# Inverse square roots moved from GpSimd to VectorE, and gathered into shared groups, in a cross-attention stage on Trainium2

## The chip, the cores and the metric

The kernel runs on one core of one Trainium2 chip. The metric is the device time of one execution, in microseconds. The trace is one profiled execution; its times are counted from the first instruction.

## What is computed

The kernel is a two-layer Perceiver block on a latent array of 4 x 128 rows of 512. Each layer has a cross-attention to a context of 4 x 2048 rows of 512, a self- or local attention and a feed-forward part. The change touches only the first cross-attention. Cut to what matters there (LN is a layer norm over 512 columns with learned gain and bias, rms is a root-mean-square norm over the 64 columns of a head):

```
c  = LN(context)            # 4 x 2048 x 512, beside it the 128 latent rows: 2176 rows a batch
k, v = c @ Wkv              # 16 heads of 64
q  = latents @ Wq
q  = q / max(rms(q), 1e-8) * g_q
k  = k / max(rms(k), 1e-8) * g_k
out = softmax(q k^T / 8 + mask) v
x  = x + out @ Wout + b
```

Two kinds of inverse square root are needed of every context row: 1/sqrt(var + 1e-5) for its layer norm (one number a row), and 1/rms for each of its 16 key heads.

## The kernel before

The stage is `cross0_attend`. Its work is cut into 16 units `u` (4 batches x 4 groups of 4 heads) of 17 tiles of 128 context rows (16 tiles of context, 1 of latents), so 272 tiles. One list of steps `n` from -8 to 300 is written out by hand, and every engine runs through the same steps in order, each with its own part:

- TensorE (`pe`) in step n: `project(n)` (12 matmuls that give keys and values of tile n as high and low bf16 parts), then `turn` (transposes of normalised keys) and `context` (transposes of normalised context rows) where the tables name them, then `values` and `scores` of tiles 27 and 25 steps back, then `maximum` (a matmul whose result gives the row maxima of a later softmax).
- ScalarE (`act`): copies keys (`kraw`), squares (`sq`) and values (`v`) out of PSUM, then the high halves of turned keys and of context, then the exponent and its high half (`a_phi`).
- GpSimd (`pool`): the inverse roots (`key_root`, `context_root`), the low half `a_plo` of the exponent (L602), a mask block (L550), the low half of a context piece (L577).
- VectorE (`dve`) in step n: low half of the values (L681), low half of turned keys (L701), the maximum (L723), the key norm (`key_norm`, L695), the sum of squares (`key_sum`, L688), the context norm (L712) and context statistics (L706, L707).

A unit's keys are handled in five parts `j`: four of 4 tiles (16 numbers a row), and the last tile (4 numbers). Part j has its sum of squares in step e = 17u + 3, 7, 11, 15, 16. Its norm is in step e+1. It is turned on TensorE in steps e+3 and e+4 for j < 4, and in step e+4 for j = 4. The wait of `turn` is `pe.wait_ge(kn_ready, G + 1)` with G = 5u + j, ahead of the transposes L798 and, TensorE being in order, of everything after them. Context of the next batch is prepared between: its statistics at offsets 1, 2, 5, 5 of a unit, its root at 9, its norm at 10 to 14, its four transposes at 16, 17, 21, 22; the first piece of batch 1 is 8 steps later, and batch 0 is done in the steps -8 to 10, ahead of and among the first projections.

The function `rsqrt` (L56 to L62) stands in the file but nothing calls it before the change. The roots are powers on GpSimd:

```
step(pool.tensor_scalar(rn[:, key_part(j)], ms[:, key_part(j)], DH0 * 1e-16, None, ALU.max))
pool.tensor_tensor(rn[:, key_part(j)], rn[:, key_part(j)], power[:, key_part(j)], ALU.pow).then_inc(kroot_done, 1)
```

`step` lets the engine wait until the instruction just issued has finished.

Of the kernel before, what the change touches and what calls it, by code (L numbers as in the profile page):

```python
# [7 lines left out]
F32 = mybir.dt.float32  # L8
# [3 lines left out]
ALU = mybir.AluOpType  # L12
# [3 lines left out]
P = 128  # L16
# [85 lines left out]
H0, DH0 = 16, 64  # L102
# [187 lines left out]
def cross0_attend(nc, t, keep, sb, sem):  # L290
# [24 lines left out]
    ms = sb("a0_ms", [P, 20], F32)  # L315
    rn = sb("a0_rn", [P, 20], F32)
    rstd = sb("a0_rstd", [P, 4], F32)
    power = sb("a0_power", [P, 20], F32)
# [29 lines left out]
    stat_done, kroot_done, xroot_done = sem("a0_stat_d"), sem("a0_kroot"), sem("a0_xroot")  # L348
    pool_step = sem("a0_pool")
# [18 lines left out]
    for u in range(UNITS):  # L368
        for j in range(5):
            e = NT0 * u + min(4 * j + 3, NT0 - 1)  # L370
            k_sum[e].append((u, j))
            k_norm[e + 1].append((u, j))
            if j < 4:
                for pr in range(2):
                    k_turn[e + 3 + pr].append((u, j, pr))
                for h in range(4):
                    k_max[e + 5 + h].append((u, j, h))
            else:
                k_turn[e + 4].append((u, j, 0))
                k_max[e + 7].append((u, j, 0))  # L380
# [3 lines left out]
    for b in range(B):  # L384
        for j in range(4):
            at = 4 * j - 6 if b == 0 else NT0 * (4 * (b - 1) + j)
            late = b == 1 and j == 0
            for i in range(4):
                ln_stat[at - 2 + i // 2 if b == 0 else at + ((9, 10, 13, 13) if late else (1, 2, 5, 5))[i]]\
                    .append((b, j, i))  # L390
                ln_norm[at if b == 0 else at + ((18, 21, 21, 22) if late else (10, 13, 13, 14))[i]].append((b, j, i))
                ln_turn[at + 1 + i if b == 0 else at + ((25, 26, 29, 30) if late else (16, 17, 21, 22))[i]]\
                    .append((b, j, i))
            ln_rstd[at if b == 0 else at + (17 if late else 9)].append((b, j))
            if b:
                mask_block[NT0 * (4 * b - 1) + 4 * j + 12].append((b, j))
# [35 lines left out]

    def key_part(j):

        return slice(0, 16) if j < 4 else slice(16, 20)

    with nc.Block() as block:

        @block.sync
        def _(sp):  # L440
# [74 lines left out]
            sp.wait_ge(zero_done, 2)  # L515
# [28 lines left out]
        def _(pool):  # L544
# [8 lines left out]
            step = Steps(pool, pool_step)  # L553

            def key_root(u, j):
                G = 5 * u + j
                pool.wait_ge(ss_done, G + 1)
                if G:
                    pool.wait_ge(kn_ready, G)
                step(pool.tensor_scalar(rn[:, key_part(j)], ms[:, key_part(j)], DH0 * 1e-16, None, ALU.max))  # L560
                pool.tensor_tensor(rn[:, key_part(j)], rn[:, key_part(j)], power[:, key_part(j)], ALU.pow)\  # L561
                    .then_inc(kroot_done, 1)

            def context_root(b, j):
                n = 4 * b + j
                pool.wait_ge(stat_done, 4 * n + 4)
                if n:
                    pool.wait_ge(xn_ready, 4 * n)
                step(pool.tensor_scalar(rstd[:], mv[:, n % 2, :, 1], 1e-5, None, ALU.add))
                pool.tensor_tensor(rstd[:], rstd[:], power[:, 0:4], ALU.pow).then_inc(xroot_done, 1)  # L570

# [7 lines left out]
            pool.memset(power[:], -0.5).then_inc(zero_done, 1)  # L579
            pool.memset(q_low[:], 0.0).then_inc(zero_done, 1)  # L580
            pool.wait_ge(zero_done, 2)
            pool.memset(v[:, :, :, DH0:DH0 + 1], 1.0).then_inc(ones_ready, 1)
            for n in range(FIRST, 0):
                for b, j in ln_rstd[n]:
                    context_root(b, j)
                for b, j, c in ln_turn[n]:
                    context_low(b, j, c)
# [4 lines left out]
            for n in range(LAST):  # L592
                for u, j in k_norm[n]:
                    key_root(u, j)
                for b, j in ln_rstd[n]:
                    context_root(b, j)
# [77 lines left out]
        def _(dve):  # L674
# [9 lines left out]
            def key_sum(u, j):  # L684
                G = 5 * u + j
                if G:
                    dve.wait_ge(kroot_done, G)
# [4 lines left out]
            def key_norm(u, j):  # L692
                dve.wait_ge(kroot_done, 5 * u + j + 1)
                kr = kraw[:, (5 * u + j) % 3, 0:size[j], :].rearrange("p i (h d) -> p (i h) d", d=DH0)
                dve.scalar_tensor_tensor(kr, kr, DH0 ** 0.5, per_head(rn[:, key_part(j)], 4 * size[j], DH0),  # L695
                                         ALU.mult, ALU.mult).then_inc(kn_ready, 1)
# [6 lines left out]
            def context_stat(b, j, i):  # L703
                n = 4 * b + j
                dve.wait_ge(ctx_in[n % 2], 16 * (n // 2 + 1))
                step(dve.bn_stats(st[:, i, :], xn[:, n % 2, i, :]))  # L706
                dve.bn_aggr(mv[:, n % 2, i, :], st[:, i, :]).then_inc(stat_done, 1)  # L707

            def context_norm(b, j, i):
                n = 4 * b + j  # L710
                dve.wait_ge(xroot_done, n + 1)
                dve.tensor_scalar(xn[:, n % 2, i, :], xn[:, n % 2, i, :], mv[:, n % 2, i, 0:1],  # L712
                                  rstd[:, i:i + 1], ALU.subtract, ALU.mult).then_inc(xn_ready, 1)
# [31 lines left out]
            for n in range(FIRST, LAST):  # L745
# [9 lines left out]
                for u, j in k_norm[n]:  # L755
                    key_norm(u, j)
# [2056 lines left out]
```

## Time and profile before

| what | value |
|---|---|
| median of 3 runs | 2681.82 us (2673.37 to 2688.54) |
| the profiled execution, its own time | 2673.37 us |
| its span in the trace | 2671.6 us |
| TensorE busy over the span | 88% |
| VectorE, ScalarE, GpSimd busy | 62%, 60%, 42% |
| the stage `cross0_attend` | from about 94 to 1284 us |

Busy time says how much an engine does, and not that others wait for it. The question for each row is which engine the others wait for in the stage of the change. A line of the timeline has start, duration, engine, source line, operation, output <- inputs, count, and in brackets the idle time before it with what ended it. Matmuls are pipelined: a 128x512 one is shown with 0.38 us, and the next starts 0.22 us after it.

### The profile page before, as it was taken

The page shows a single profiled execution, that of the slowest core. Times are in us where ns is not written, and L with a number is a line of the kernel's source. Part 1 is how long each engine was busy: PE and PEld are TensorE (multiplying, and loading weights), DVE is VectorE, ACT ScalarE, POOL GpSimd, SP SyncE. Part 2 cuts the span into 40 slices and gives each one's busy share as a digit, 9 for nine tenths or more (in the row PEclk, how much of TensorE's full clock was granted, in tenths as well). Part 3 has the DMA queues.
Part 4 walks back from the last instruction along what each step waited for, and adds up shares of the span by engine and source line. Part 5 has one row for each costly group of instructions (what it writes and reads, how often), then busy time and mean ns, then how long its engine had stood idle before and what let it go on. Part 6 is the DMA issues. An engine that isn't in the chain of part 4 may idle for free. (4 is left out here: it accounts for less than half of the span.)

```text
span 2671.6 us, 57444 instructions
## 1 busy us (share of the span) xinstructions
PE 2347.0 (88%) x21892; PEld 1526.2 (57%) x22210; DVE 1645.9 (62%) x3086; ACT 1592.9 (60%) x2934; POOL 1115.5 (42%) x896
## 2 busy tenths in 40 slices
PE   5389999999999999998688699995799899996885
PEld 2245666666666665655345477773567676774442
DVE  4466666666666655554146399995777777763126
ACT  3246666666666666666225288984477777777103
POOL 2345666556755675446100000003466666656000
PEclk9599999999999999999889799997999999997887
DMA  4322233223322231111352479994533434221302
GB/s 129 96 73 78 67 112 91 71 71 115 91 71 69 83 89 39 38 39 34 115 206 70 155 283 364 363 337 169 165 116 117 125 116 130 86 87 53 106 0 81
DMA packets 256291, 314.10 MB, mean 118 GB/s; under 512 B 71425, under 2 KB 182913, under 8 KB 255121
## 3 DMA queue, kind: packets, MB, share of 16 engines
q1 hardware_dynamic: 252064, 302.28, 35.4%
q10 hardware_dynamic: 3312, 6.03, 0.6%
q8 instruction: 177, 2.90, 0.5%
q0 software_dynamic: 640, 2.10, 0.3%
q14 instruction: 98, 0.80, 0.1%
HBM read 226.56 MB, written 48.10 MB: 103 GB/s over the span
## 5 line engine op out<-in xcount | busy, mean ns | idle before, releaser
L602 POOL TENSOR_TENSOR a_plo<-a_p,a_phi 128x512 bf16<-128x512 f32 x272 | 331.1, 1218 | 406.0 <-ACT a_phi L658 403.8
L788 PE MATMUL ps<-w_lo,a_xhi 128*128 128x512 bf16 x1078 | 409.7, 380 | 2.0 <-issue 0.2
L787 PE MATMUL ps<-w_hi,a_xhi 128*128 128x512 bf16 x1054 | 400.5, 380 | 2.6
L789 PE MATMUL ps<-w_hi,a_xlo 128*128 128x512 bf16 x1039 | 394.7, 380 | 0.5
L1937 POOL TENSOR_TENSOR a_plo<-a_p,a_phi 128x512 bf16<-128x512 f32 x256 | 303.1, 1184 | 179.9 <-ACT a_phi L1974 175.1
L624 ACT ACTIVATE a_kraw<-ps 128x256 f32<-128x256 f32 x272 | 104.2, 383 | 381.3 <-PE ps L789 378.7
L681 DVE TENSOR_TENSOR a_v<-ps,a_v 128x256 bf16<-128x256 f32 x272 | 114.7, 422 | 327.7 <-ACT a_v L626 327.5
L2069 DVE CUSTOM_DVE_ANT_0 a_junk<-ps,a_biasrow 128x512 bf16<-128x512 f32 x256 | 176.2, 688 | 115.6 <-PE ps L2184 88.1
L1969 ACT ACTIVATE a_p<-ps,a_mcol 128x512 f32<-128x512 f32 x256 | 174.9, 683 | 93.7 <-PE ps L2202 87.1
L561 POOL TENSOR_TENSOR a_rn<-a_rn,a_power 128x16 f32<-128x16 f32 (+1 forms) x80 | 204.0, 2550 | 6.6
L695 DVE SCALAR_TENSOR_TENSOR a_kraw<-a_kraw,a_rn 128x1024 f32<-128x1024 f32 (+1 forms) x80 | 129.7, 1621 | 92.7 <-POOL a_rn L561 92.7
L789 PEld LDWEIGHTS ps<-w_hi,a_xlo 128*128 128x128 bf16 x1088 | 106.7, 98 | 129.2 <-issue 1.4
L723 DVE CUSTOM_DVE_ANT_0 a_junk<-ps,a_mrow 128x512 bf16<-128x512 f32 x256 | 174.6, 682 | 9.4 <-PE ps L819 4.9
L2167 PE MATMUL ps<-a_whi,a_chi 128*128 128x128 bf16 x1024 | 178.0, 219 | 0.0
L2167 PE MATMUL ps<-a_wlo,a_chi 128*128 128x128 bf16 x1024 | 178.0, 219 | 0.0
L2167 PE MATMUL ps<-a_whi,a_clo 128*128 128x128 bf16 x1024 | 178.0, 219 | 0.0
L654 ACT ACTIVATE a_p<-ps,a_mcol 128x512 f32<-128x512 f32 x256 | 175.4, 685 | 2.9 <-PE ps L839 1.0
L788 PEld LDWEIGHTS ps<-w_lo,a_xhi 128*128 128x128 bf16 x1088 | 106.7, 98 | 122.8 <-issue 1.1
L658 ACT ACTIVATE a_phi<-a_p 128x512 bf16<-128x512 f32 x272 | 171.2, 630 | 8.6
L1974 ACT ACTIVATE a_phi<-a_p 128x512 bf16<-128x512 f32 x256 | 161.2, 630 | 8.1
L787 PEld LDWEIGHTS ps<-w_hi,a_xhi 128*128 128x128 bf16 x1088 | 106.8, 98 | 97.7 <-issue 1.1
L838 PE MATMUL ps<-a_qboth,a_ks 128*128 128x128 bf16 x1088 | 150.6, 219 | 5.5 <-DVE a_d L733 1.0
(433 smaller groups left out, 6743.4 us busy)
## 6 DMA issues: line engine op xcount, KB each, us to landing
e_wst<-in_L_ffn_W SPq DMA_DIRECT2D x46, 2048.0 KB, 10.3
a_xn<-in_ctx SPq DMA_DIRECT2D x16, 1024.0 KB, 5.6
a_ks<-a_khi SPq DMA_DIRECT2D x256, 64.0 KB, 2.0
a_ks<-a_klo SPq DMA_DIRECT2D x256, 64.0 KB, 2.0
a_ct<-in_ctxT SPq DMA_DIRECT2D x16, 1024.0 KB, 5.9
a_ks<-k1h_d SPq DMA_DIRECT2D x128, 128.0 KB, 2.5
k1h_d<-a_khi SPq DMA_DIRECT2D x64, 128.0 KB, 2.0
k1l_d<-a_klo SPq DMA_DIRECT2D x64, 128.0 KB, 1.7
```

The source lines that it names most:

```text
L561: pool.tensor_tensor(rn[:, key_part(j)], rn[:, key_part(j)], power[:, key_part(j)], ALU.pow)\
L602: pool.tensor_tensor(p_lo[:, m % 3, :], p32[:, m % 2, :], p_hi[:, m % 3, :], ALU.subtract)\
L654: act.activation(p32[:, m % 2, :], ps[:, m % 2, :], ACT.Exp, **bias).then_inc(exp_done, 1)
L658: act.activation(p_hi[:, m % 3, :], p32[:, m % 2, :], ACT.Copy).then_inc(phi_done, 1)
L723: dve.tensor_tensor_reduce(junk[:], ps[:, bank_m(x), :], mrow[:, j * 512:(j + 1) * 512], 1.0, -3e38, ALU.add, ALU.max, mx[:, h, j:j + 1]). ...
L787: pe.matmul(out, x_hi[:, c, tile], w_hi[:, c, g, :], start=(c == 0), stop=False)
L788: pe.matmul(out, x_hi[:, c, tile], w_lo[:, c, g, :], start=False, stop=False)
L789: last = pe.matmul(out, x_lo[:, c, tile], w_hi[:, c, g, :], start=False, stop=(c == C - 1))
L1937: pool.tensor_tensor(p_lo[:, m % 3, :], p32[:, m % 2, :], p_hi[:, m % 3, :], ALU.subtract)\
L1969: act.activation(p32[:, m % 2, :], ps[:, m % 2, :], ACT.Exp, bias=mcol[:, u // 4, s:s + 1])\
L2069: dve.tensor_tensor_reduce(junk[:], ps[:, bank_m(x), :], biasrow[:, u // 4 % 2, j * 512:(j + 1) * 512], 1.0, -3e38, ALU.add, ALU.max, mx[: ...
L2167: last = pe.matmul(ps[:, VP, i * P:(i + 1) * P], x[:, b % 2, c, tile], w[:, 1, c, quad], start=(c == 0 and k == 0), stop=(c == C - 1 and k ...
```

## The change

The inverse roots leave GpSimd. On VectorE a new function `roots(n)` takes the place of `key_norm`: it clamps the sums of all key parts that are due in step n, adds 1e-5 to the context variances if they are due, runs the function `rsqrt` once over the span of columns from the first to the last of these parts, and then multiplies the keys. `rsqrt` is one integer-typed tensor_scalar and three rounds of three instructions, each followed by a wait for its end:

```
step(dve.tensor_scalar(y.bitcast(I32), x.bitcast(I32), -0.5, float(0x5F3759DF), ALU.mult, ALU.add))
for _ in range(3):
    step(dve.scalar_tensor_tensor(half, y, -0.5, y, ALU.mult, ALU.mult))
    step(dve.tensor_tensor(half, half, x, ALU.mult))
    step(dve.scalar_tensor_tensor(y, half, 1.5, y, ALU.add, ALU.mult))
```

So that parts share a group, the norm of part j = 3 goes from step e+1 = 17u+16 to step 17(u+1), where the norm of part j = 4 already is, and the root of the context from offset 9 to offset 8, where the norm of part j = 1 is. The steps in which keys are turned stay. The key multiply becomes a tensor_tensor, and the waits between VectorE and GpSimd for roots go.

```diff
--- before.py
+++ after.py
@@ -312,10 +312,9 @@
     v = sb("a0_v", [P, VR, 4, VW], BF16)
     kraw = sb("a0_kraw", [P, 3, 4, 256], F32)
     sq = sb("a0_sq", [P, 2, 4, 256], F32)
-    ms = sb("a0_ms", [P, 20], F32)
-    rn = sb("a0_rn", [P, 20], F32)
-    rstd = sb("a0_rstd", [P, 4], F32)
-    power = sb("a0_power", [P, 20], F32)
+    ms = sb("a0_ms", [P, 24], F32)
+    rn = sb("a0_rn", [P, 24], F32)
+    rh = sb("a0_rh", [P, 24], F32)
     q_both = sb("a0_qboth", [P, 3, 4, P], BF16)
     q_low = sb("a0_qlow", [P, 3, 4, P], BF16)
     p32 = sb("a0_p32", [P, 2, 512], F32)
@@ -345,8 +344,6 @@
     xhi_done, xlo_done = sem("a0_xhi_d"), sem("a0_xlo_d")
     proj_mm, vhi_done, vlo_done = sem("a0_proj"), sem("a0_vhi"), sem("a0_vlo")
     ss_done, kn_ready = sem("a0_ss_d"), sem("a0_kn")
-    stat_done, kroot_done, xroot_done = sem("a0_stat_d"), sem("a0_kroot"), sem("a0_xroot")
-    pool_step = sem("a0_pool")
     kt_tp, kthi_done, ktlo_done = sem("a0_kt_tp"), sem("a0_kthi"), sem("a0_ktlo")
     zero_done, ones_ready = sem("a0_zero"), sem("a0_ones")
     mcol_ready, mrow_ready = sem("a0_mcol_r"), sem("a0_mrow_r")
@@ -369,7 +366,7 @@
         for j in range(5):
             e = NT0 * u + min(4 * j + 3, NT0 - 1)
             k_sum[e].append((u, j))
-            k_norm[e + 1].append((u, j))
+            k_norm[NT0 * (u + 1) if j >= 3 else e + 1].append((u, j))
             if j < 4:
                 for pr in range(2):
                     k_turn[e + 3 + pr].append((u, j, pr))
@@ -391,7 +388,7 @@
                 ln_norm[at if b == 0 else at + ((18, 21, 21, 22) if late else (10, 13, 13, 14))[i]].append((b, j, i))
                 ln_turn[at + 1 + i if b == 0 else at + ((25, 26, 29, 30) if late else (16, 17, 21, 22))[i]]\
                     .append((b, j, i))
-            ln_rstd[at if b == 0 else at + (17 if late else 9)].append((b, j))
+            ln_rstd[at if b == 0 else at + (17 if late else 8)].append((b, j))
             if b:
                 mask_block[NT0 * (4 * b - 1) + 4 * j + 12].append((b, j))
 
@@ -430,9 +427,11 @@
     def max_index(u, j, h):
         return NT0 * u + 4 * j + h
 
+    CTX = slice(16, 20)
+
     def key_part(j):
 
-        return slice(0, 16) if j < 4 else slice(16, 20)
+        return slice(0, 16) if j < 4 else slice(20, 24)
 
     with nc.Block() as block:
 
@@ -512,7 +511,7 @@
             latents(0)
             mask_row(0)
             load(0, 2)
-            sp.wait_ge(zero_done, 2)
+            sp.wait_ge(zero_done, 1)
             queries(0)
             queries(1)
             load(0, 3)
@@ -550,25 +549,6 @@
                 pool.tensor_scalar(mrow[:, cols], mrow8[:, cols], 1.0, BIG, ALU.subtract, ALU.mult)\
                     .then_inc(mrow_ready, 1)
 
-            step = Steps(pool, pool_step)
-
-            def key_root(u, j):
-                G = 5 * u + j
-                pool.wait_ge(ss_done, G + 1)
-                if G:
-                    pool.wait_ge(kn_ready, G)
-                step(pool.tensor_scalar(rn[:, key_part(j)], ms[:, key_part(j)], DH0 * 1e-16, None, ALU.max))
-                pool.tensor_tensor(rn[:, key_part(j)], rn[:, key_part(j)], power[:, key_part(j)], ALU.pow)\
-                    .then_inc(kroot_done, 1)
-
-            def context_root(b, j):
-                n = 4 * b + j
-                pool.wait_ge(stat_done, 4 * n + 4)
-                if n:
-                    pool.wait_ge(xn_ready, 4 * n)
-                step(pool.tensor_scalar(rstd[:], mv[:, n % 2, :, 1], 1e-5, None, ALU.add))
-                pool.tensor_tensor(rstd[:], rstd[:], power[:, 0:4], ALU.pow).then_inc(xroot_done, 1)
-
             def context_low(b, j, c):
                 x = 16 * b + 4 * j + c
                 pool.wait_ge(xhi_done, x + 1)
@@ -576,13 +556,9 @@
                 hi, lo = (x_hi[:, c, cols], x_lo[:, c, cols]) if b == 0 else (xs_hi[:, x % 2, :], xs_lo[:, x % 2, :])
                 pool.tensor_tensor(lo, xf[:, x % 2, :], hi, ALU.subtract).then_inc(xlo_done, 1)
 
-            pool.memset(power[:], -0.5).then_inc(zero_done, 1)
             pool.memset(q_low[:], 0.0).then_inc(zero_done, 1)
-            pool.wait_ge(zero_done, 2)
             pool.memset(v[:, :, :, DH0:DH0 + 1], 1.0).then_inc(ones_ready, 1)
             for n in range(FIRST, 0):
-                for b, j in ln_rstd[n]:
-                    context_root(b, j)
                 for b, j, c in ln_turn[n]:
                     context_low(b, j, c)
             pool.wait_ge(vec_in, 48)
@@ -590,10 +566,6 @@
             for j in range(4):
                 mask(0, j)
             for n in range(LAST):
-                for u, j in k_norm[n]:
-                    key_root(u, j)
-                for b, j in ln_rstd[n]:
-                    context_root(b, j)
                 m = n - LAG
                 if 0 <= m < N:
                     pool.wait_ge(phi_done, m + 1)
@@ -683,17 +655,26 @@
 
             def key_sum(u, j):
                 G = 5 * u + j
-                if G:
-                    dve.wait_ge(kroot_done, G)
                 dve.tensor_reduce(ms[:, key_part(j)], sq[:, G % 2, 0:size[j], :].rearrange("p i (h d) -> p (i h) d", d=DH0),
                                   AX.X, ALU.add).then_inc(ss_done, 1)
                 dve.wait_ge(ss_done, G + 1)
 
-            def key_norm(u, j):
-                dve.wait_ge(kroot_done, 5 * u + j + 1)
-                kr = kraw[:, (5 * u + j) % 3, 0:size[j], :].rearrange("p i (h d) -> p (i h) d", d=DH0)
-                dve.scalar_tensor_tensor(kr, kr, DH0 ** 0.5, per_head(rn[:, key_part(j)], 4 * size[j], DH0),
-                                         ALU.mult, ALU.mult).then_inc(kn_ready, 1)
+            def roots(n):
+
+                parts = []
+                for u, j in k_norm[n]:
+                    parts.append(key_part(j))
+                    step(dve.tensor_scalar(ms[:, key_part(j)], ms[:, key_part(j)], 1.0 / DH0, 1e-16, ALU.mult, ALU.max))
+                for b, j in ln_rstd[n]:
+                    parts.append(CTX)
+                    step(dve.tensor_scalar(ms[:, CTX], mv[:, (4 * b + j) % 2, :, 1], 1e-5, None, ALU.add))
+                if parts:
+                    span = slice(min(p.start for p in parts), max(p.stop for p in parts))
+                    rsqrt(dve, step, rn[:, span], rh[:, span], ms[:, span])
+                for u, j in k_norm[n]:
+                    kr = kraw[:, (5 * u + j) % 3, 0:size[j], :].rearrange("p i (h d) -> p (i h) d", d=DH0)
+                    dve.tensor_tensor(kr, kr, per_head(rn[:, key_part(j)], 4 * size[j], DH0), ALU.mult)\
+                       .then_inc(kn_ready, 1)
 
             def key_low(u, j, pr):
                 dve.wait_ge(kthi_done, turn_index(u, j, pr) + 1)
@@ -704,13 +685,12 @@
                 n = 4 * b + j
                 dve.wait_ge(ctx_in[n % 2], 16 * (n // 2 + 1))
                 step(dve.bn_stats(st[:, i, :], xn[:, n % 2, i, :]))
-                dve.bn_aggr(mv[:, n % 2, i, :], st[:, i, :]).then_inc(stat_done, 1)
+                step(dve.bn_aggr(mv[:, n % 2, i, :], st[:, i, :]))
 
             def context_norm(b, j, i):
                 n = 4 * b + j
-                dve.wait_ge(xroot_done, n + 1)
                 dve.tensor_scalar(xn[:, n % 2, i, :], xn[:, n % 2, i, :], mv[:, n % 2, i, 0:1],
-                                  rstd[:, i:i + 1], ALU.subtract, ALU.mult).then_inc(xn_ready, 1)
+                                  rn[:, 16 + i:17 + i], ALU.subtract, ALU.mult).then_inc(xn_ready, 1)
 
             def maximum(u, j, h):
                 x = max_index(u, j, h)
@@ -752,8 +732,7 @@
                     key_low(u, j, pr)
                 for u, j, h in k_max[n]:
                     maximum(u, j, h)
-                for u, j in k_norm[n]:
-                    key_norm(u, j)
+                roots(n)
                 for u, j in k_sum[n]:
                     key_sum(u, j)
                 for b, j, i in ln_norm[n]:
```

## Rows read from the trace of the kernel before

**Rows 1.** The page, part 1: busy time by engine over the span.
```profile
PE 2347.0 (88%) x21892; PEld 1526.2 (57%) x22210; DVE 1645.9 (62%) x3086; ACT 1592.9 (60%) x2934; POOL 1115.5 (42%) x896
```

**Rows 2.** Windows: one stretch of the steady part, with the granted clock.
```profile
400.00:600.00 200.00, 198.25 (x1751) 121.65 (x1783) 126.42 (x251) 131.05 (x286) 122.74 (x97) 1.00 0.28 77
```

**Rows 3.** Waits of TensorE, first from 200 to 1236 us, then over the stage.
```profile
PE ps L823 <- DVE a_mx L723: 0.8, 1, 0.8
...
PE ps L806 <- DVE a_xn L712: 35.8, 3, 26.7
```

**Rows 4.** Groups of instructions by line, 94 to 1285 us.
```profile
L695 DVE SCALAR_TENSOR_TENSOR a_kraw<-a_kraw,a_rn 128x1024 f32<-128x1024 f32 x64 | 116.2, 1816 | 71.0 <-POOL a_rn L561 71.0
L712 DVE TENSOR_SCALAR a_xn<-a_xn,a_mv,a_rstd 128x512 f32<-128x512 f32 x64 | 50.6, 820 | 11.5 <-POOL a_rstd L570 11.5
...
L561 POOL TENSOR_TENSOR a_rn<-a_rn,a_power 128x16 f32<-128x16 f32 x64 | 187.4, 2929 | 5.3
```

**Rows 5.** Timeline of VectorE over the end of one unit.
```profile
607.29 1.23 DVE L695 SCALAR_TENSOR_TENSOR a_kraw<-a_kraw,a_rn 128x1024 f32<-128x1024 f32 x1 [0.68 <-POOL a_rn L561]
...
610.18 0.69 DVE L723 CUSTOM_DVE_ANT_0 a_junk<-ps,a_mrow 128x512 bf16<-128x512 f32 x1
610.80 0.08 DVE L723 DVE_READ_ACCUMULATOR2_ANT a_mx<- 128x1 f32 x1
```

**Rows 6.** Timeline of TensorE over the same stretch.
```profile
609.77 0.38 PE L819 MATMUL ps<-a_ks,a_qboth 128*128 128x512 bf16 x1
609.98 0.38 PE L787 MATMUL ps<-w_hi,a_xhi 128*128 128x512 bf16 x1
...
612.57 0.60 PE L798 MATMUL ps<-identf,a_kraw 128*128 128x128 f32 x4
...
616.84 0.60 PE L798 MATMUL ps<-identf,a_kraw 128*128 128x128 f32 x4
```

**Rows 7.** Short and like-shaped VectorE instructions elsewhere, by line.
```profile
L1564 DVE SCALAR_TENSOR_TENSOR e_delta<-e_delta,e_e 128x16 f32<-128x16 f32 x1 | 0.2, 176 | 0.0
L1575 DVE TENSOR_TENSOR e_more<-e_more,e_cum 128x16 f32<-128x16 f32 x1 | 0.2, 176 | 0.0
...
L245 DVE TENSOR_TENSOR c_q<-c_q,c_gqk x4: 1218/1219/1224, 69.2 to 72.7; 128x1024 f32<-128x1024 f32 x4
```

**Rows 8.** Timeline: a short instruction waited for, and the next.
```profile
637.40 0.17 DVE L729 TENSOR_REDUCE a_m<-a_mx 128x4 f32<-128x20 f32 x1
637.61 0.89 DVE L733 TENSOR_SCALAR a_d<-identb,a_m 128x128 bf16<-128x128 bf16 x4
```

**Rows 9.** Timeline: key norm and GpSimd at once; durations min/median/max of L733.
```profile
661.75 2.17 DVE L695 SCALAR_TENSOR_TENSOR a_kraw<-a_kraw,a_rn 128x1024 f32<-128x1024 f32 x1 [0.91 <-POOL a_rn L561]
661.68 1.15 POOL L602 TENSOR_TENSOR a_plo<-a_p,a_phi 128x512 bf16<-128x512 f32 x1
...
L733 DVE TENSOR_SCALAR a_d<-identb,a_m x64: 241/243/648, 215.0 to 1254.9; 128x128 bf16<-128x128 bf16 x64
```

**Rows 10.** Timeline of GpSimd over the stretch of the two timelines above.
```profile
612.16 1.28 POOL L602 TENSOR_TENSOR a_plo<-a_p,a_phi 128x512 bf16<-128x512 f32 x1 [0.19 <-ACT a_phi L658]
613.40 1.16 POOL L577 TENSOR_TENSOR a_xslo<-a_xf,a_xshi 128x512 bf16<-128x512 f32 x1
```

**Rows 11.** Timeline: the end of a unit without context work.
```profile
1102.48 0.38 PE L819 MATMUL ps<-a_ks,a_qboth 128*128 128x512 bf16 x1
1105.28 0.60 PE L798 MATMUL ps<-identf,a_kraw 128*128 128x128 f32 x4
...
1103.40 0.63 ACT L658 ACTIVATE a_phi<-a_p 128x512 bf16<-128x512 f32 x1
```

**Rows 12.** Timeline of TensorE: the end of the last unit.
```profile
1240.96 0.66 PE L798 MATMUL ps<-identf,a_kraw 128*128 128x128 f32 x4 [2.83 <-DVE a_kraw L695]
```

**Rows 13.** TensorE after two idle times, with the windows' granted clock.
```profile
138.07 1.12 PE L806 MATMUL ps<-identf,a_xn 128*128 128x128 f32 x4 [4.37 <-DVE a_xn L712]
135.00:140.00 5.00, 1.93 (x7) 1.31 (x8) 4.20 (x6) 0.82 (x2) 1.36 (x2) 0.74 0.13 50
...
1897.04 0.39 PE L2184 MATMUL ps<-a_ks,a_qs 128*128 128x512 bf16 x1 [3.11 <-POOL a_v L1931]
1895.00:1900.00 5.00, 2.96 (x30) 2.02 (x31) 2.23 (x6) 1.64 (x2) 1.76 (x2) 1.00 0.96 299
```

## The prediction, made before the changed kernel ran

> **What bounds the kernel now.** I read the page first: TensorE is busy 88% of the span, VectorE 62%, GpSimd 42% [rows 1]. That is a mean over nine stages, and the change lies in one of them, so next I read windows inside that stage. From 400 to 600 us TensorE is busy 198.25 of 200 us at a granted clock of 1.00, VectorE 126, GpSimd 123 [rows 2]. Then the waits: from 200 to 1236 us TensorE waited 0.8 us in all for another engine; over the whole stage the largest is 35.8 us, before context norms at its start, one of them 26.7 us behind the first load [rows 3]. So the steady part is bound by TensorE alone. Nothing that shortens VectorE's or GpSimd's work can give time there, and anything that makes TensorE wait is lost in full. What there is to win lies in the ramp ahead of it and in the drain behind it.
>
> Groups by line show what the change aims at: 64 large key norms waited 71.0 us for GpSimd's powers of 2.93 us each, the context norms 11.5 us [rows 4]. These are waits of an engine with 37% idle time, and cost nothing by themselves.
>
> **The change part by part.**
>
> Group count. Key norms are due in 4 steps of each unit (offsets 4, 8, 12 and 17, the last with two parts): 64 groups. Batch 0's context adds 4 alone; the other 12 fall into key groups. Instructions: 68 x 10 of `rsqrt`, 80 clamps, 16 additions: 776.
>
> Price of one. A 16-column scalar_tensor_tensor or tensor_tensor takes 0.176 us [rows 7]. A waited-for instruction of 0.17 us has its successor 0.21 us after its start [rows 8], so 0.04 us for the wait, and 0.215 us a link in the chain. An ordinary group has 11 links, 2.4 us; the group at a unit's end has 12 (two clamps), 2.58 us. All 776 come to 167 us of VectorE over some 1100 us, 30 us in each 200: from 63% to about 78% busy [rows 2]. VectorE does not become the bound. (The Trainium skill, "VectorE: DVE Perf Modes", section on rules for kernel authors, says that chained VectorE instructions should be kept few and that the semaphores between them are not what costs. The two rows agree: 0.17 of each 0.21 us is the instruction.)
>
> The key multiply stays at about 1.22 us: 1.219 for a tensor_tensor of this size [rows 7], 1.23 for the old form when alone [rows 5].
>
> GpSimd loses its 64 powers of 2.93 us and the smaller ones. That frees its queue for the low halves that `values` waits for; TensorE did not wait for them in the steady part, so this is worth at most the few waits at the ends.
>
> The ordinary groups (offsets 4, 8, 12) have two steps until their keys are turned. The worst of them is offset 4, where GpSimd has a low half of the exponent and one of the context. By the working for the unit's end below, its keys are ready one link (0.215 us) earlier than 616.97, at 616.75 on that clock, and are turned one step later than there, at 616.84 [rows 6]. A margin of 0.1 us: I take no loss, and up to 1 us for each of 11 as its bound.
>
> **The moved norm.** This is where I expect the time to go. Part j = 3 was normed in step 16: 607.29 to 608.52 [rows 5]. TensorE turned it, in step 18, at 612.57, right behind the projection that began at 609.98 [rows 6]; 4 us to spare. Now its group runs in step 17, behind that step's maximum, which VectorE ends at 610.88 [rows 5] because it waits for TensorE's matmul of 609.77 [rows 6]. The chain in order:
>
> - Without anything in its way: 610.88 + 2.58 (12 links) + 1.22 (multiply of part 3, which comes before that of part 4) = 614.68. TensorE wants it at 612.57: it waits 2.1 us. Behind `turn` in its queue stand values, scores, maximum and the next projection, and nothing is idle that could take them up.
> - GpSimd is in its way. A key norm that began 0.07 us after a GpSimd low half took 2.17 us where it takes 1.23 alone, about the rest of the other's 1.15 us longer, and an instruction of 0.243 us took up to 0.648 [rows 9]. So two such instructions run one after the other. In step 17 GpSimd starts a low half at 612.16 and has the context's next, each 1.15 us alone [rows 9, 10]. Six links are done by 612.16. The seventh waits until 613.31 and ends by 613.5; the second GpSimd instruction holds until 614.7; five links make 615.75; the multiply ends at 616.97. TensorE waits 4.4 us.
> - Without context work in the step: the matmul of the maximum starts at 1102.48, and by the same 1.11 us from it (609.77 to 610.88) the group starts at 1103.6. The high half of the exponent ends at 1104.03, GpSimd holds from then to 1105.2; ten links and the multiply end at 1108.6, against 1105.28 [rows 11]. TensorE waits 3.3 us.
>
> The Trainium skill, "SBUF — State Buffer", section on who interferes with whom, says that a VectorE instruction with two SBUF inputs, or in a two-port mode, and a GpSimd instruction that reads SBUF exclude each other for a whole instruction. The key norm's 2.17 us agrees. Without that rule the sum would have the first line's 2.1 us at each unit's end.
>
> Units: context transposes stand at offsets 16 and 17 of units 1 to 11, so 11 ends of 4.4 us = 48.4. Units 12, 13, 14: 3 x 3.3 = 9.9. Unit 0 ends in the ramp with an idle GpSimd: 2.1. The last end has no projection between, but TensorE already waits 2.83 us there [rows 12]; I take +2, with 0 and 4.4 as ends. Sum 62.4 us.
>
> **The clock.** After 4.37 us idle TensorE's granted clock was at half: 4 transposes took 1.12 us instead of 0.60, and the window reads 0.74, which is 2.6 us at half and 1.3 us lost. After 3.11 us idle it stayed at 1.00 [rows 6, 13]. Waits of 4.4 us are near the first, so I let half of the 11 pay: 7 us, with 0 and 14 as bounds.
>
> **The ramp.** The context norms' 11.5 us of waiting [rows 4] is replaced by 4 groups of 11 links, 9.5 us: 2 us. With it, roots no longer queue behind GpSimd's context halves and masks. Together with the low halves at the ends I take 3 us off, 0 to 10 as bounds.
>
> **Sum:** 62.4 + 7 - 3 = 66 us on the profiled execution's own 2673.4 (span 2671.6 and 1.8 around it): 2740. The median of the runs shown is 8.4 us above that execution and they spread over 15 us; I name 2744, between the two bases.
>
> **Rivals.** 0.5% (13 us) is about what a measurement of this kernel can tell from no change.
>
> A, the overlap with GpSimd costs nothing: short instructions slip between, and each end pays 2.1 us. For it: no row shows a chain of short ones beside GpSimd, and L733's median is uncontended. Against it: L733's longest. 15 x 2.1 + 2 - 3 = +30: 2704.
>
> B, it costs more: all 11 clock drops (+7) and 1 us at each offset 4 (+11), on the median's base: about 2740 + 18 + 8 = 2766.
>
> C, faster: the norm is not late. This needs the group within 612.57 - 1.22 - 610.88 = 0.47 us, 0.04 us a link, a fifth of any row's. Then only the ramp is left, up to 10 us and the 4 us for low halves: 2660 to 2670. It decides at that price of a link and nowhere above.
>
> D, no change to be told: TensorE makes up the wait because work behind it is then readier, or the links cost half and GpSimd does not interfere: 1.29 us less at each end leaves 15 x 0.8 + 2 - 3 = 11 us. About 2684.
>
> E, VectorE becomes the bound. It has 37% of its time to give, about 407 of 1100 us, and 776 links at 0.215 us take 167. It decides at 0.52 us a link; each further 0.05 us would cost 39 us: 2744 + 39 = 2783.
>
> **Chances:** the forecast 0.50, A 0.17, B 0.16, E 0.04, D 0.09, C 0.04. Slower 0.87, same 0.09, faster 0.04. The range 2700 to 2775 takes in A, the forecast and B with some microseconds for the base; the likeliest case's own is 2725 to 2755.
>
> **What the new profile would show.** TensorE's L798 idle before it, released by VectorE's multiply, about 16 times, 3 to 4.4 us, and once a unit: right. If those waits are near 2 us, A; if they are absent, the moved norm was not on the path and I am wrong. Links of `rsqrt` at 0.17 to 0.18 us with a few at 1 us or more are the overlap; none longer means A. L695's successor should be near 1.22 us, VectorE near 78%, GpSimd's powers gone, TensorE's clock below 1.00 in some slices of the stage. Waits at L798 in other places than the unit's end are B.

## The result, and the profile after

The changed kernel takes 2773.62 us (median of 4 runs, 2771.52 to 2777.70), the kernel before 2680.74 us on the same chip: ratio 1.0339, interval 1.032 to 1.0357. That is 93 us slower. I had forecast 2744, with 2725 to 2755 for the likeliest case and a range to 2775. The sign and the place held, and the range by 1.4 us; the size was short by 30 us and lies outside the likeliest case's own range. The profiled execution took 2772.17 us, with a span of 2770.4: 98.8 us over the one of before.

The page's first part, against [rows 1]:

```profile
PE 2404.3 (87%) x22210; PEld 1544.3 (56%) x22210; DVE 1810.2 (65%) x3862; ACT 1594.4 (58%) x2934; POOL 854.7 (31%) x703
```

GpSimd lost 261 us of work and VectorE took on 164, in 776 instructions more. Neither is what costs. A stretch of the steady part, against [rows 2], and then the whole of it:

```profile
400.00:600.00 200.00, 187.97 (x1625) 114.50 (x1624) 138.11 (x338) 121.12 (x264) 70.77 (x57) 0.96 0.25 69
...
200.00:1236.00 1036.00, 981.51 (x8417) 592.18 (x8416) 724.97 (x1806) 625.30 (x1366) 345.95 (x284) 0.97 0.26 71
```

TensorE, which had been busy 198.25 of 200 us at full clock, is busy 187.97 at 0.96. It now waits, and part of what it does it does slowly. What it waits for, from 94 to 1390 us (against [rows 3]; each line: total, times, longest):

```profile
PE ps L777 <- DVE a_kraw L676: 61.9, 16, 5.7
PE ps L785 <- DVE a_xn L692: 36.0, 3, 28.0
```

The first line is the transposes of the normed keys, once at each unit's end. The second was there before. VectorE at a unit's end (compare [rows 5]):

```profile
653.80 0.08 DVE L703 DVE_READ_ACCUMULATOR2_ANT a_mx<- 128x1 f32 x1
653.80 0.38 DVE L667 TENSOR_SCALAR a_ms<-a_ms 128x16 f32<-128x16 f32 x2
654.22 0.18 DVE L58 TENSOR_SCALAR a_rn<-a_ms 128x24 int32<-128x24 int32 x1
...
655.08 0.18 DVE L60 SCALAR_TENSOR_TENSOR a_rh<-a_rn 128x24 f32<-128x24 f32 x1
655.30 1.05 DVE L61 TENSOR_TENSOR a_rh<-a_rh,a_ms 128x24 f32<-128x24 f32 x1
656.39 1.07 DVE L62 SCALAR_TENSOR_TENSOR a_rn<-a_rh,a_rn 128x24 f32<-128x24 f32 x1
657.49 0.18 DVE L60 SCALAR_TENSOR_TENSOR a_rh<-a_rn 128x24 f32<-128x24 f32 x1
...
658.15 1.56 DVE L676 TENSOR_TENSOR a_kraw<-a_kraw,a_rn 128x1024 f32<-128x1024 f32 x2
```

GpSimd and TensorE in the same microseconds:

```profile
655.16 1.15 POOL L574 TENSOR_TENSOR a_plo<-a_p,a_phi 128x512 bf16<-128x512 f32 x1 [2.00 <-ACT a_phi L630]
656.27 1.15 POOL L557 TENSOR_TENSOR a_xslo<-a_xf,a_xshi 128x512 bf16<-128x512 f32 x1
```

```profile
659.43 1.12 PE L777 MATMUL ps<-identf,a_kraw 128*128 128x128 f32 x4 [3.69 <-DVE a_kraw L676]
```

Read them together. The group starts with the reading of the maximum (653.80), its links come at 0.21 to 0.22 us, and two links take 1.05 and 1.07 us instead of 0.18: exactly while GpSimd has its two low halves of 1.15 us. The multiply starts at 658.15, and TensorE, idle for 3.69 us, begins the four transposes at half clock (1.12 us against 0.60 in [rows 6]).

**Where the 93 us are.** The sum of squares of part 4 (L688 before, L658 after) is issued once in every unit, so its start times cut the stage into equal pieces of work. Before (unit 0's is at 193.48):

```profile
254.73 0.41 DVE L688 TENSOR_REDUCE a_ms<-a_sq 128x4 f32<-128x256 f32 x1
...
325.41 0.41 DVE L688 TENSOR_REDUCE a_ms<-a_sq 128x4 f32<-128x256 f32 x1
```

After:

```profile
198.13 0.41 DVE L658 TENSOR_REDUCE a_ms<-a_sq 128x4 f32<-128x256 f32 x1
...
266.41 0.41 DVE L658 TENSOR_REDUCE a_ms<-a_sq 128x4 f32<-128x256 f32 x1
...
342.65 0.41 DVE L658 TENSOR_REDUCE a_ms<-a_sq 128x4 f32<-128x256 f32 x1
```

A unit took 70.7 us before and takes 76 to 77.8 now. The same cut for the kernels of this study (a piece from one such start to the next holds the end of the unit before, so units 2 to 12 hold the ends of units 1 to 11), in us over the one of before (its own pieces in the first line; the last piece runs to the first product with the output weights, at 1299.56 before and 1392.40 after):

| kernel | to unit 0's end | unit 1 | units 2 to 12 | 13 to 15 | the last end and drain | in all |
|---|---|---|---|---|---|---|
| before | 193.5 | 61.2 | 779.3 | 206.8 | 58.7 | 1299.6 |
| after | +4.7 | +7.0 | +64.8 | +11.7 | +4.7 | +92.8 |
| norm back | +7.6 | +5.8 | +18.4 | +0.8 | +2.7 | +35.3 |
| move only | -5.3 | +1.8 | +44.4 | +2.2 | +4.6 | +47.8 |
| GpSimd holds | +4.9 | +7.0 | +37.7 | +7.0 | +5.0 | +61.7 |
| one round | -5.0 | +2.8 | +21.4 | +6.1 | +3.3 | +28.7 |
| two rounds | -1.8 | +4.1 | +55.0 | +8.0 | +4.7 | +70.1 |
| norm back, one round | -3.5 | +0.5 | -1.0 | +0.8 | -1.2 | -4.4 |
| ends on GpSimd | +5.0 | +2.2 | -0.7 | -0.1 | +2.5 | +8.9 |
| turn last | +4.9 | +6.8 | +51.0 | +7.9 | +8.6 | +79.3 |
| both | +5.2 | +6.8 | +10.6 | +3.3 | +6.1 | +32.0 |

All rows are read from one profiled execution each. The stage's 92.8 us are close to the difference of the medians, 92.9; the other 6 us between the two profiled executions lie behind the stage, in code that is the same.

### The profile page after: what moved, and what is told of

Its sections match the earlier page's. It is cut to its first block and busy times, and to the rows that moved or that the text cites. A ratio compares the mean times of both kernels' runs of the same rounds, so it can differ in the third digit from the quotient of the medians.

```text
span 2770.4 us, 58313 instructions
## 1 busy us (share of the span) xinstructions
PE 2404.3 (87%) x22210; PEld 1544.3 (56%) x22210; DVE 1810.2 (65%) x3862; ACT 1594.4 (58%) x2934; POOL 854.7 (31%) x703
## 5 line engine op out<-in xcount | busy, mean ns | idle before, releaser
L766 PE MATMUL ps<-w_hi,a_xhi 128*128 128x512 bf16 x1088 | 419.0, 385 | 0.0
L767 PE MATMUL ps<-w_lo,a_xhi 128*128 128x512 bf16 x1088 | 418.2, 384 | 0.0
L768 PE MATMUL ps<-w_hi,a_xlo 128*128 128x512 bf16 x1088 | 417.3, 384 | 0.0
L818 PE MATMUL ps<-a_qlow,a_ks 128*128 128x128 bf16 x1088 | 155.9, 224 | 0.0
L777 PE MATMUL ps<-identf,a_kraw 128*128 128x128 f32 x544 | 89.5, 287 | 63.1 <-DVE a_kraw L676 61.9
```

Of the source, the lines that this page charges most:

```text
L766: pe.matmul(out, x_hi[:, c, tile], w_hi[:, c, g, :], start=(c == 0), stop=False)
L767: pe.matmul(out, x_hi[:, c, tile], w_lo[:, c, g, :], start=False, stop=False)
L768: last = pe.matmul(out, x_lo[:, c, tile], w_hi[:, c, g, :], start=False, stop=(c == C - 1))
```

## The experiments

Ratios are to the kernel before in the same call. Edits are to the changed kernel unless the text names the kernel before.

**Is it the moved norm, or the groups?** The first run puts part 3's norm back into its own step and keeps the rest, the second moves the norm alone in the kernel before.

```diff
-            k_norm[NT0 * (u + 1) if j >= 3 else e + 1].append((u, j))
+            k_norm[e + 1].append((u, j))
```

> The changed kernel with part 3's norm back in its old step (17u+16), in a group of its own: 80 groups on VectorE instead of 68, everything else as changed. Theory (the loss is the moved norm, and the half clock that follows its waits): the 16 waits of TensorE before the key transposes vanish, the granted clock is 1.00 from 200 to 1200 us, and the time is that of the kernel before less about 3 us: 2678, ratio 0.995 to 1.003. Rival 1 (the loss is VectorE's added work): 12 more groups make it no better than the changed kernel, 2770 or more. Rival 2 (the margin of 0.1 us at offset 4 fails): about 11 waits of up to 1 us there, 2690.

Measured: 2716.27 us, ratio 1.0143 (1.0121 to 1.0166). The waits for the key norm at the units' ends are gone (but for the last), but 38 us stay, and the expectation missed them: by the table 13 up to the end of unit 1, 18 in units 2 to 12. TensorE's longest row of waits from 220 to 1236 us, and one of them on VectorE and TensorE:

```profile
PE ps L777 <- DVE a_klo L682: 19.0, 12, 1.8
```

```profile
269.69 1.07 DVE L58 TENSOR_SCALAR a_rn<-a_ms 128x4 int32<-128x4 int32 x1
...
272.17 1.00 DVE L61 TENSOR_TENSOR a_rh<-a_rh,a_ms 128x4 f32<-128x4 f32 x1
...
273.41 0.42 DVE L676 TENSOR_TENSOR a_kraw<-a_kraw,a_rn 128x256 f32<-128x256 f32 x1
274.09 0.68 DVE L682 TENSOR_TENSOR a_klo<-ps,a_khi 128x512 bf16<-128x512 f32 x1
...
274.91 0.63 PE L777 MATMUL ps<-identf,a_kraw 128*128 128x128 f32 x4 [1.60 <-DVE a_klo L682]
```

Parts 3 and 4 now have a group each, in two steps that follow each other. The second, though of 4 columns, is hit by GpSimd twice, and the low half of turned keys, which TensorE needs before it may write its buffer again, queues behind it. So the end of a unit has no room on VectorE for a group, wherever it stands; moved, it costs 65 us in units 2 to 12, not moved 18.

```diff
-            k_norm[e + 1].append((u, j))
+            k_norm[NT0 * (u + 1) if j >= 3 else e + 1].append((u, j))
...
-                    dve.wait_ge(kroot_done, G)
+                    dve.wait_ge(kroot_done, G - 1 if j == 4 else G)
```

> The kernel before, powers on GpSimd and all, with only the moved norm: part 3's root and norm in step 17(u+1). (The wait ahead of part 4's sum is for the root before the last, as its columns are its own.) Theory (the moved norm): GpSimd starts the root behind its context low half at about 610.7 on the old clock, 3.2 us for clamp and power, multiply 1.2 to 2.2: keys at 615 to 616, TensorE waits 2.6 to 3.6 us at each of 15 ends, and the clock falls after some: 50 to 75 us, 2730 to 2755. Rival (the loss comes from the links on VectorE): the move costs less than 13 us, ratio below 1.005.

Measured: 2728.04 us, ratio 1.019 (1.0172 to 1.0209). Waits over the stage:

```profile
PE ps L798 <- DVE a_kraw L695: 36.2, 16, 5.7
```

With the roots still on GpSimd, the move by itself costs 50 us, the lower end of the 50 to 75 expected. The waits were not as expected, 2.6 to 3.6 us at each end: they were 1.97 us at eight ends, 4.2 at units 3, 7 and 11, and 0.5 to 0.6 at units 0, 12, 13 and 14. This kernel also shows what the clock adds. Its units last 72.9 or 74.5 us, with the same wait of 1.97 us. A stretch behind an end of either kind:

```profile
322.00:342.00 20.00, 18.04 (x171) 11.13 (x170) 10.03 (x21) 13.20 (x30) 11.37 (x10) 1.00 0.21 57
...
472.00:492.00 20.00, 18.04 (x149) 10.69 (x148) 9.40 (x21) 12.38 (x26) 10.56 (x10) 0.91 0.17 48
```

TensorE is idle equally long in both (18.04 busy of 20). In the second the granted clock was 0.91, so it worked at its lower level for a while, and the unit is 1.6 us longer.

**Does GpSimd lengthen the group?** In the step of the moved norm GpSimd holds its low halves back until that norm (part 3) is done.

```diff
                 m = n - LAG
+                if n and n % NT0 == 0 and n <= N:
+                    pool.wait_ge(kn_ready, 5 * (n // NT0 - 1) + 4)
```

> The changed kernel; in the step of the moved norm GpSimd waits for that norm before it makes its low halves, so no GpSimd instruction runs beside the chain. Theory (overlap with GpSimd is about 1.6 us of each wait, and the rest is the 12 links and the multiply): waits of 2.0 to 2.2 us at each end, 33 us in all, no half clock as they stay under 3.1 us; 2680 + 33 = about 2713. Rival 1 (overlap costs nothing): waits stay at 3.7, 2770. Rival 2 (the low halves then come late): TensorE's waits move to the matmuls of the values, 2740 or more.

Measured: 2741.45 us, ratio 1.0239 (1.0216 to 1.0262). Waits over the stage:

```profile
PE ps L779 <- DVE a_kraw L678: 38.6, 16, 4.9
```

A typical end waits 1.92 us instead of 3.69: the overlap is worth 1.8 us an end, as two links lengthened by 0.9 us say. The time did not fall to the 2713 that I expected, though. It is in the range of Rival 2, but TensorE does not wait for GpSimd's low halves in the steady part as that rival has it. Among the ends of units 1 to 11, five of the eight without the wait at units 3, 7 and 11 still have the longer unit behind them (74.5 us against 72.8), and 12 us up to the end of unit 1 stay.

**How do wait and time go with the length of the chain?** Newton rounds in `rsqrt`, three as changed:

```diff
-    for _ in range(3):
+    for _ in range(1):
```

> The changed kernel with one Newton round instead of three in the inverse root (its values are less exact): 6 links fewer in each group. Theory: 6 x 0.22 = 1.3 us off each wait, so 3.7 becomes 2.4 where GpSimd interferes as before, and less where the chain now ends before GpSimd's second instruction: 20 to 38 us of waits, and no half clock: 2700 to 2720. Rival (the clock falls with any such wait): the half clock stays, only 20 to 30 us go: 2745. Rival (links are hidden and the wait has another cause): 2770.

Measured: 2708.80 us, ratio 1.0114 (1.0088 to 1.0141). From 94 to 1390 us:

```profile
PE ps L777 <- DVE a_kraw L676: 26.9, 16, 4.4
```

An ordinary end waits 0.61 us and the piece with it takes 71.5 us; the ends of units 3, 7 and 11 wait 3.35 us, and their pieces take 75.7 to 77, so the half clock is not gone there. The time is inside the 2700 to 2720 expected. With two rounds in the same place:

> The changed kernel with two Newton rounds (9 links and two clamps less 3): between the one-round run and the changed kernel. Theory: waits at the units' ends 3 x 0.22 = 0.65 us shorter than in the changed kernel, 3.0 where they were 3.7, short enough for the clock to stay up at some of them: 2735 to 2750. Rival (only GpSimd's two instructions count): 3.6 us as before, 2765.

Measured: 2746.46 us (one run). From 220 to 1236 us:

```profile
PE ps L777 <- DVE a_kraw L676: 41.2, 13, 4.0
```

An ordinary end waits 3.03 us; seven of eight have the longer unit. And the norm back in its step with one round:

> Norm back in its old step and one Newton round in place of three (values less exact): 5 links in an ordinary group where the first run had 11. The first run left 12 waits of 1.6 to 1.8 us for the low half of turned keys at the units' ends, where VectorE has two groups in consecutive steps. Theory (VectorE is too full there, though only 79% busy over a stretch): 12 links less in these two steps, 2.6 us, is more than the 1.7 us, so the waits vanish and the time is that of the kernel before, within 0.3%: 2672 to 2686. Rival (GpSimd's halves or the merged order do it, not the number of links): 12 waits of 1.7 us stay, 2700.

Measured: 2677.43 us, ratio 0.9989 (0.9976 to 1.0002), which can't be told from no change. A stretch of it:

```profile
400.00:600.00 200.00, 198.26 (x1751) 121.76 (x1783) 136.91 (x319) 131.03 (x286) 76.67 (x61) 1.00 0.29 77
```

That is the steady part of [rows 2], with GpSimd relieved of over a third of its work and nothing won by it.

**Are the groups inside a unit free?** Parts 3 and 4 have their powers on GpSimd and their old steps; parts 0 to 2 and the context keep the new code (new helper lines are left out here).

```diff
-            k_norm[NT0 * (u + 1) if j >= 3 else e + 1].append((u, j))
+            k_norm[e + 1].append((u, j))
...
+                for u, j in k_norm[n]:
+                    if j >= 3:
+                        key_root(u, j)
...
+                    if j >= 3:
+                        dve.wait_ge(kroot_done, 2 * u + j - 2)
```

> A mixture: parts 3 and 4 of each unit have their root as a power on GpSimd and their norm in the old steps, as in the kernel before; parts 0 to 2 and the context have the shared groups of links on VectorE (multiply in the old form, factor 1). Theory (only the unit's end is short of time; groups with two steps until the turn are hidden): no wait of TensorE over 0.5 us between 220 and 1236 us, and what is left against the kernel before is the ramp, up to +9 us: 2680 to 2690, ratio 1.000 to 1.004. Rival (any link on VectorE costs): half of the first run's loss or more stays, ratio above 1.007.

Measured: 2685.97 us, ratio 1.0025 (1.0014 to 1.0036). From 220 to 1236 us:

```profile
PE ps L799 <- DVE a_klo L704: 0.3, 1, 0.3
```

They are free: units 2 to 15 take what they took before. What is left of the stage's 8.9 us is 7 up to the end of unit 1 and 2.5 behind the last end. In the ramp TensorE waits, from 130 to 270 us, in the changed kernel (this kernel has the same 8.6 us)

```profile
PE ps L785 <- DVE a_klo L682: 8.6, 3, 4.5
PE ps L785 <- DVE a_xn L692: 4.8, 1, 4.8
```

and in the kernel before

```profile
PE ps L806 <- DVE a_klo L701: 6.6, 3, 2.8
PE ps L806 <- DVE a_xn L712: 4.4, 1, 4.4
```

The wait for a low half of turned keys goes from 2.8 to 4.5 us. Behind it and behind the wait for a context norm (4.8 us for 4.4) the granted clock is down for longer. The windows, first after, then before:

```profile
140.00:160.00 20.00, 15.52 (x61) 7.23 (x60) 13.63 (x39) 7.95 (x18) 5.10 (x4) 0.76 0.06 14
```

```profile
140.00:160.00 20.00, 15.26 (x80) 8.21 (x79) 11.06 (x20) 10.75 (x23) 9.37 (x9) 0.98 0.11 27
```

TensorE does 61 matmuls there instead of 80. VectorE is 13.63 us busy there instead of 11.06, and GpSimd 5.10 instead of 9.37. The six kernels with three rounds in the ramp reach unit 0's end 4.7 to 7.6 us later than the kernel before, and this one's median is slower by an interval clear of 1, so a cost of three rounds there is shown. How it goes with fewer is not. One round came out 3.5 and 5 us shorter and two 1.8 shorter, but the kernel of the move alone, whose code up to there is the old one, came out 5.3 us shorter too: 1.8 of it because its first statistics began earlier (98.39 us for 100.14), the rest in a ramp of the same code. One and two rounds can't be told from the old code by that.

**Can time be won in the ramp?** In the kernel before, batch 0's mask blocks on GpSimd, which stand ahead of all roots from step 0 on, are spread over steps 3, 7, 11 and 15.

```diff
-            for j in range(4):
-                mask(0, j)
...
+                if n in (3, 7, 11, 15):
+                    mask(0, n // 4)
```

> The kernel before with one edit in the ramp: the four mask blocks of batch 0, which stand in one piece of 7.9 us in GpSimd's queue ahead of context halves and roots, go to steps 3, 7, 11 and 15. Theory: TensorE's wait of 4.4 us at 138 us falls to 1 us or less, its clock stays up, and the kernel is 3 to 6 us faster, ratio 0.998 to 0.999. Rival: the wait moves to the next context norm, 1.000.

Measured: 2677.74 us, ratio 1.0002 (0.9991 to 1.0013).

```profile
134.28 0.66 PE L806 MATMUL ps<-identf,a_xn 128*128 128x128 f32 x4 [2.05 <-DVE a_xn L712]
...
147.82 1.09 PE L806 MATMUL ps<-identf,a_xn 128*128 128x128 f32 x4 [3.80 <-DVE a_klo L701]
```

The wait of 4.37 us [rows 13] shrank to 2.05, and the next grew from 2.8 to 3.80 and got the half clock in its place. That is the rival of the expectation: the roots' place behind the masks was worth nothing by itself.

**Do waits and clock make the whole loss?** To the changed kernel: the first turn of part 3 goes behind the step's values, scores and maximum on TensorE, and its copy behind the exponent on ScalarE.

```diff
                 for u, j, pr in k_turn[n]:
-                    turn(u, j, pr)
+                    if (j, pr) != (3, 0):
+                        turn(u, j, pr)
...
                 if 0 <= m < N and late:
                     values(m)
+                for u, j, pr in k_turn[n]:
+                    if (j, pr) == (3, 0):
+                        turn(u, j, pr)
```

> The changed kernel; in the one step of each unit in which TensorE waits for the moved norm, the transposes stand behind that step's values, scores and maximum instead of ahead of them (on ScalarE the copy stands behind the exponent). Theory (what stands behind the waiting instruction could have been done meanwhile): 1.24 us of work goes ahead of the wait, so 3.7 us becomes 2.4 to 2.5 and 4.7 becomes 3.4; 13 x 1.24 = 16 us less, and the half clock at fewer ends: 2735 to 2757. Rival (the order does not matter, or a later low half makes a new wait one step on): 2765 or more.

Measured: 2760.57 us, ratio 1.0295 (1.0263 to 1.0327). From 220 to 1236 us:

```profile
PE ps L781 <- DVE a_kraw L680: 36.5, 13, 4.4
```

In that stretch the waits fell by 13 us, and units 2 to 12 take 13.8 us less; an ordinary end waits 2.45 us, as expected, and six of eight have the longer unit. The time lies just above the 2735 to 2757 expected: by the table the last end and the drain lose almost 4 us more than in the changed kernel. With GpSimd held as well:

> Both remedies at once: the transposes behind the step's other work, and GpSimd's low halves of that step behind the norm. Theory: 1.92 - 1.24 = 0.7 us of wait at each end, too short for the half clock; what is left is 16 x 0.7 = 11 us, the ramp's 4 to 8 us: 2690 to 2700, ratio 1.005 to 1.008. Rival (the half clock does not depend on the length of the wait alone): 2710 or more with short waits.

Measured: 2708.48 us, ratio 1.0105 (1.0076 to 1.0135). From 220 to 1236 us, and a stretch of it:

```profile
PE ps L783 <- DVE a_kraw L682: 12.9, 14, 1.6
```

```profile
600.00:800.00 200.00, 195.37 (x1724) 119.77 (x1753) 145.83 (x368) 131.73 (x285) 77.97 (x63) 1.00 0.30 84
```

The waits are down to 0.67 us at most ends, the clock is full again, and units 2 to 12 lose 10.6 us instead of 64.8, about what the waits at their eleven ends add up to (10.2). That it still is 32 us slower is in the table: 12 up to the end of unit 1, and 6 behind the last end, more than my expectation allowed for.

**The clock, over all runs.** Among the eight ends of units 1 to 11 that are alike (those of units 3, 7 and 11 wait longer), the wait and the length of the unit were:

| kernel | wait at such an end | the unit without and with half clock | ends with it |
|---|---|---|---|
| one round | 0.61 us | 71.5, - | 0 of 8 |
| both | 0.67 us | 71.6, - | 0 of 8 |
| GpSimd holds | 1.92 us | 72.8, 74.5 | 5 of 8 |
| move only | 1.97 us | 72.9, 74.5 | 4 of 8 |
| turn last | 2.45 us | 73.3, 75.0 | 6 of 8 |
| two rounds | 3.03 us | 73.9, 75.5 | 7 of 8 |
| after | 3.69 us | -, 75.9 to 76.2 (six), 77.2 (two) | 8 of 8 |

The step between the two lengths is 1.6 to 1.7 us in every kernel that has both. Without it a unit is its 70.7 us, the wait, and about 0.2 us. By that the changed kernel pays 1.3 to 1.6 us at six of the eight ends and 2.6 at the two others.

## Why the prediction came out as it did

The forecast's sum was 66 us: 62.4 of waits, 7 of clock, 3 off for the ramp. The stage's 93 us come apart like this: new waits at the ends 59, half clock about 22, ramp 7 (4.7 before unit 0's end, 2 in unit 1), and some 5 for small losses at and behind the ends, among them 2 in the drain. So the step that failed in size is the clock, short by 15 us, and the one that failed in sign is the ramp, off by 10; the small losses stood in no term. That 2773.62 still lay in the range to 2775 is in part luck: its upper end was set by rival B, whose second term (1 us at each offset 4) came out as nothing.

- **What bounds the kernel, and where the loss is: right.** Each wait of TensorE was lost in full, the 64 powers' departure gained nothing (norm back with one round), and the ordinary groups at offsets 4, 8 and 12 cost nothing (ends on GpSimd, and no waits there in the changed kernel).
- **The moved norm's chain: right, within 6%.** 62.4 us of new waits forecast, 59 measured: the 61.9 at 16 places, less the 2.83 us that the last end had waited before. Its parts are off in both directions: the 11 ends with context 3.7 us (4.65 at units 3, 7, 11) for 4.4, which is 43.5 for 48.4 us; ends without 3.1 for 3.3; unit 0's 3.36 for 2.1, with no GpSimd instruction beside its chain; the last 2.9 for 2. The prediction had GpSimd hold the seventh and the eighth link; it held the eighth and the ninth, for 1.05 and 1.07 us.
- **Rival A (no interference): refuted.** Its 2 us an end is what one sees when GpSimd is made to hold (1.92); without that it is 3.69. The Trainium skill, "SBUF — State Buffer", section on who interferes with whom, has a VectorE instruction with two SBUF inputs excluded from start to end by a GpSimd instruction that reads SBUF. The trace agrees even for 24 columns: 1.05 us for 0.18.
- **The price of a link and of the key multiply: right.** 0.18 us in 0.21 to 0.22. The multiply's group of 64 fell from 1816 to 1225 ns.

```profile
L676 DVE TENSOR_TENSOR a_kraw<-a_kraw,a_rn 128x1024 f32<-128x1024 f32 x64 | 78.4, 1225 | 2.2
...
L61 DVE TENSOR_TENSOR a_rh<-a_rh,a_ms 128x16 f32<-128x16 f32 x111 | 19.4, 175 | 3.8
L61 DVE TENSOR_TENSOR a_rh<-a_rh,a_ms 128x24 f32<-128x24 f32 x48 | 18.4, 384 | 1.7
```

  The 24-column group's mean of 384 ns beside 175 is the overlap again. VectorE's share came out at 70% of the stage (725 of 1036 us), not 78%: I added the new links to the old share without taking off what the key multiply gives back, nor the stretch of the time itself. Rival E (VectorE the bound) was far off as a rate.
- **The clock: mis-sized, the largest error.** "I let half of the 11 pay: 7 us, with 0 and 14 as bounds." All 11 paid, and so did the end of unit 0 and one of the ends without context (a unit of 73.9 us beside two of 72.3), most of them 1.3 to 1.7 us and some above 2: about 22 us, outside my bounds. The price was misread as well. My window ended at 140 us, and the half clock did not:

```profile
135.00:145.00 10.00, 6.93 (x30) 3.75 (x31) 4.63 (x7) 3.68 (x8) 5.54 (x5) 0.83 0.07 25
```

  A clock of 0.83 over 10 us is 1.7 us lost, where I read 1.3 from its first 2.6 us at half; 1.6 to 1.7 is the step between the units of like waits. And two rows were too few. I read [rows 13] as a length of wait, with 4.37 us above and 3.11 below; the runs have half clock behind some waits of 1.9 us and behind most of 3 us. The 3.11 us row stood in another stage.
- **The ramp: the sign was wrong.** "I take 3 us off, 0 to 10 as bounds"; it cost 7, outside my bounds. I compared the waits that go (11.5 us) with the links that come (9.5 us), as if nobody stood behind them on VectorE. The low halves of turned keys stand there, and TensorE's wait for one is 1.7 us longer, with half clock behind it. Up to unit 0's end the kernels with three rounds are 4.7 to 7.6 us later than before; with one and two rounds they lie within what the old code itself shows (0 to 5.3 us earlier), so where the term changes its sign is open. It isn't settled either which of the groups in the ramp does it, as they were not tried one by one.
- **The other rivals.** D and C are refuted by the waits. B (2766) is nearest in number; it named the right missing item, the clock at all 11 ends, with a wrong companion (offset 4).

One belief fell that stood behind the whole reading: that the move alone was at fault. Norm back was expected to give the time back, and still cost 38 us: 18 of them in units 2 to 12, as a group of eleven links beside GpSimd's low halves does not fit into a unit's last steps in either place, and 13 up to the end of unit 1.

## What to carry over

In a kernel whose first engine is saturated, find the step in which it takes up a result, write down the slack (here 4 us), and check every chain that is moved or lengthened against it; the 62% busy of the engine that took the work said nothing on that. Add the clock to each wait that recurs: here, where TensorE waited 2 to 4 us per round, half to all of the like rounds took 1.3 to 2.6 us more on top of the wait. The chain of short VectorE instructions waited out the GpSimd subtractions that it met (two links of 1.05 and 1.07 us for 0.18), so count those beside the links, and look at what is queued behind the chain on its engine, in the ramp too.

## What the runs showed of the hardware that I had not expected

- Half clock behind waits of only 1.9 to 2 us in an otherwise full TensorE, at about half of the places and not at others with the same wait (the table above). With waits of 1.8 us and less at the ends of units 0 to 14 it was not seen. What decides between like ends in one kernel is open.
- GpSimd's exclusion hits the smallest instruction as hard as a large one: a 4-column tensor_tensor took 1.00 us and a 4-column tensor_scalar 1.07 us while GpSimd had a 1.15 us instruction.
